# Another order for a pair's work in a fused attention and expert kernel

## The diff under test

- TensorE's projection of pair i+2's first tile is cut in two (queries and keys, then values) and placed between the last three score items of pair i+1 instead of behind them. VectorE makes the low part of that tile's input ahead of the maximum of item 3.
- The turned second norm of pair i-1 is split: its first part comes before the transposed scores, its second behind two of them. ScalarE copies the parts out before the first two exponentials.
- The embedding of pair i+2 comes behind transposed item 3; the router's counts come behind the embedding (before, behind a projection). VectorE does both rotary steps before the first norm's moments of pair i+2.
- The banks of the projections, the embedding and the router are exchanged between X and PV for most pairs, and with that the waits at the start of the weighted sums: the first half now waits for the third tile's rotary step and values.
- GpSimd scatters the token numbers of pair i-1 behind the first norm of pair i+2, and, but for the last pair, waits for the weighted sums of pair i first.

```diff
@@ -408,15 +408,21 @@
-        logit_cols, count_cols = X[:, 1, 256:256 + 3 * E], X[:, 1, 288:288 + 4 * E]
+        def logit_cols(p):
+            return (X if p == PAIRS - 1 else PV)[:, 1, 256:256 + 3 * E]
+        def count_cols(p):
+            return (X if p == PAIRS - 1 else PV)[:, 1, 288:288 + 4 * E]
...
-            return (PV, PV if p else SC[0], X)[t]
+            return (PV, X, PV)[t] if p else (PV, SC[0], X)[t]
...
-            return (PV if p == 1 else X)[0:PR, 0, 0:D]
+            return (PV if p else X)[0:PR, 0, 0:D]
@@ -621,12 +627,15 @@
                     low_x2(i - 1)
-                    scatter_ids(i - 1, 13)
                 if i + 1 < PAIRS:
...
                     first_norm(i + 2)
+                if i:
+                    if i + 1 < PAIRS:
+                        pool.wait_ge(pv_ready.sem, pv_ready.at(i, 2))
+                    scatter_ids(i - 1, 13)
                 if i == PAIRS - 1:
@@ -744,8 +753,9 @@
-            def turned_x2(i):
-                for k, (tiles, bank) in enumerate(((slice(0, 2), X[:, 0, :]), (slice(2, 3), X[:, 1, 0:256]))):
+            def turned_x2(i, parts=range(2)):
+                for k in parts:
+                    tiles, bank = ((slice(0, 2), X[:, 0, :]), (slice(2, 3), X[:, 1, 0:256]))[k]
                     act.wait_ge(x2_turned.sem, x2_turned.at(i, k + 1))
@@ -781,31 +791,30 @@
                                ).then_inc(mT_ready.sem, 1)
-                exponentials(i, range(0, 2))
+                if i:
+                    turned_x2(i - 1, range(0, 1))
+                exponentials(i, range(0, 1))
+                if i:
+                    turned_x2(i - 1, range(1, 2))
+                exponentials(i, range(1, 2))
                 if following:
                     high_pack(i + 1, 0)
-                if i:
-                    turned_x2(i - 1)
                 exponentials(i, range(2, 3))
                     high_x2(i - 1)
-                exponentials(i, range(3, 4))
+                exponentials(i, range(3, 5))
                 if following:
                     values(i + 1, 1)
-                exponentials(i, range(4, 5))
+                    high_pack(i + 1, 1)
+                    values(i + 1, 2)
+                exponentials(i, range(5, 8))
                 if following:
-                    values(i + 1, 2)
-                exponentials(i, range(5, 6))
-                if following:
-                    high_pack(i + 1, 1)
-                exponentials(i, range(6, 8))
+                    high_pack(i + 1, 2)
...
                     evict_odd(i)
-                if 0 <= i < PAIRS - 1:
-                    high_pack(i + 1, 2)
                 if i < PAIRS - 1:
@@ -1093,13 +1102,16 @@
                     embedding(i + 2)
+                elif following:
+                    rotary(i + 1, 1)
                 if i:
                 if i + 2 < PAIRS:
+                    rotary(i + 1, 1)
+                if following:
+                    rotary(i + 1, 2)
+                if i + 2 < PAIRS:
                     first_moments(i + 2)
-                if following:
-                    rotary(i + 1, 1)
-                    rotary(i + 1, 2)
@@ -1142,12 +1154,10 @@
                     moments(i, h[i], stats2, mv2, ln2)
-                if following:
-                    maxima(i + 1, range(3, 4))
                 if i + 2 < PAIRS:
                 if following:
-                    maxima(i + 1, range(4, 7))
+                    maxima(i + 1, range(3, 7))
@@ -1298,8 +1308,8 @@
                 pe.sem_inc(passed.sem, 1)
-                if i == 1:
-                    pe.wait_ge(rope.sem, rope.at(0, 3))
+                if i:
+                    pe.wait_ge(rope.sem, rope.at(i - 1, 3))
                 for c in range(KP):
@@ -1334,20 +1344,26 @@
                         pe.wait_ge(oT_ready.sem, oT_ready.at(i - 2, 3))
-                elif t == 1 and i:
+                elif t == 2 and i:
                     pe.wait_ge(rope.sem, rope.at(i, 3))
-                elif t == 2 and i and i + 1 < PAIRS:
-                    pe.wait_ge(emb_added.sem, emb_added.at(i + 1, 2))
-                bank = proj_banks(i, t)
-                split_product(bank[:, 0, :], tokens(xT, t),
+                    if i + 1 < PAIRS:
+                        pe.wait_ge(emb_added.sem, emb_added.at(i + 1, 2))
+                split_product(proj_banks(i, t)[:, 0, :], tokens(xT, t),
                               [(wq_h[:, c, 0:2 * D], wq_l[:, c, 0:2 * D]) for c in range(2)]).then_inc(qkv_ready.sem, 1)
-                if t == 1 and i:
+            def value_rows(i, t):
+                if t == 2 and i:
                     pe.wait_ge(v_ready.sem, v_ready.at(i, 1))
-                if t == 2 and i > 1:
-                    pe.wait_ge(route.sem, route.at(i - 2, 9))
-                split_product(bank[:, 1, 0:D], tokens(xT, t),
+                    if i > 1:
+                        pe.wait_ge(route.sem, route.at(i - 2, 9))
+                split_product(proj_banks(i, t)[:, 1, 0:D], tokens(xT, t),
                               [(wq_h[:, c, 2 * D:3 * D], wq_l[:, c, 2 * D:3 * D]) for c in range(2)]
                               ).then_inc(qkv_ready.sem, 1)
+            def project(i, t):
+                queries_keys(i, t)
+                value_rows(i, t)
@@ -1420,23 +1436,24 @@
-            def turn_x2(i):
+            def turn_x2(i, parts):
                     pe.wait_ge(h1_ready.sem, h1_ready.at(i, 2))
-                for t in range(2):
-                    pe.wait_ge(xn2_done.sem, xn2_done.at(i, t + 1))
-                    ins = turn_rows(X[:, 0, :], xn2, t, D * t)
-                ins.then_inc(x2_turned.sem, 1)
-                pe.wait_ge(xn2_done.sem, xn2_done.at(i, 3))
-                turn_rows(X[:, 1, :], xn2, 2, 0).then_inc(x2_turned.sem, 1)
+                for k in parts:
+                    for t in (range(0, 2), range(2, 3))[k]:
+                        pe.wait_ge(xn2_done.sem, xn2_done.at(i, t + 1))
+                        ins = turn_rows(X[:, k, :], xn2, t, D * (t % 2))
+                    ins.then_inc(x2_turned.sem, 1)
...
                 pe.wait_ge(x2T_ready.sem, x2T_ready.at(i, 2))
+                if i + 2 < PAIRS:
+                    pe.wait_ge(v_ready.sem, v_ready.at(i + 2, 1))
                 for t in range(3):
                     for c in range(2):
-                        ins = pe.matmul(logit_cols[:, E * t:E * t + E], x2T[:, t, c, :], rw_sb[:, c, :], start=(c == 0), stop=(c == 1))
+                        ins = pe.matmul(logit_cols(i)[:, E * t:E * t + E], x2T[:, t, c, :], rw_sb[:, c, :], start=(c == 0), stop=(c == 1))
                 ins.then_inc(logits_ready.sem, 1)
@@ -1484,11 +1501,12 @@
                 ins.then_inc(negm_turned.sem, 1)
-                pe.wait_ge(mT_ready.sem, mT_ready.at(i, 2))
...
                 for n in items:
+                    if n == 0:
+                        pe.wait_ge(mT_ready.sem, mT_ready.at(i, 2))
                     if n < 2:
@@ -1541,9 +1559,9 @@
                     if i + 1 < PAIRS:
-                        pe.wait_ge(rope.sem, rope.at(i + 1, 6 + 3 * u))
-                        pe.wait_ge(v_ready.sem, v_ready.at(i + 1, 2 + u))
-                    elif u:
+                        pe.wait_ge(rope.sem, rope.at(i + 1, 9 - 3 * u))
+                        pe.wait_ge(v_ready.sem, v_ready.at(i + 1, 3 - u))
+                    elif u == 0:
                         pe.wait_ge(route.sem, route.at(i - 1, 9))
@@ -1563,20 +1581,26 @@
                 turn_maxima(i)
+                if i:
+                    turn_x2(i - 1, range(0, 1))
                 turned_scores(i, range(0, 2))
                 if i:
-                    turn_x2(i - 1)
+                    turn_x2(i - 1, range(1, 2))
                 turned_scores(i, range(2, 3))
                     route_logits(i - 1)
+                turned_scores(i, range(3, 4))
                 if i + 2 < PAIRS:
                     embed(i + 2)
-                turned_scores(i, range(3, 4))
-                if following:
+                    if i:
+                        route_counts(i - 1)
+                    turned_scores(i, range(4, 5))
                     project(i + 1, 1)
-                if i:
+                else:
+                    turned_scores(i, range(4, 5))
+                    if following:
+                        project(i + 1, 1)
                     route_counts(i - 1)
-                turned_scores(i, range(4, 5))
                 if following:
@@ -1629,9 +1653,15 @@
                 if following:
-                    scores(i + 1, [4, 5, 6])
+                    scores(i + 1, [4])
                 if i + 2 < PAIRS:
-                    project(i + 2, 0)
+                    queries_keys(i + 2, 0)
+                if following:
+                    scores(i + 1, [5])
+                if i + 2 < PAIRS:
+                    value_rows(i + 2, 0)
+                if following:
+                    scores(i + 1, [6])
```

(12 more changed lines are left out.)

## The computation

```python
h = _L0_tok_ref(x, ...)                       # patches @ w.T + b, class token, + pos
h = jnp.concatenate([h, txt], axis=1)
h = h + _L0_attn_ref(_layernorm(h), W_qkv, W_o)
h = h + _L0_ffn_ref(_layernorm(h), ...)
...
# attention
Q, K = (apply_rope(Q), apply_rope(K))
scores = jnp.where(causal, einsum('bhqd,bhkd->bhqk', Q, K) / sqrt(d_k), -inf)
out = einsum('bhqk,bhkd->bhqd', softmax(scores), V)
...
# experts
logits = x @ router_w + router_b
top1 = jnp.argmax(softmax(logits), axis=-1)
for i in range(E):
    a, g = split(x @ w1[i] + b1[i])
    y = (a * sigmoid(g)) @ w2[i] + b2[i]
    out = out + where(top1 == i, y, 0)
```

## Where the time went without the edit

| | |
|---|---|
| median of 3 runs | 366.15 us (365.61 to 371.93) |
| the profiled execution's own time, its span | 369.23 us, 367.0 us |
| PE busy | 286.9 us (78%) |
| PE weight loads | 229.9 us (63%) |
| DVE busy | 200.6 us (55%) |
| ACT busy | 142.0 us (39%) |
| POOL busy | 157.9 us (43%) |
| PE, share of the chain that ended last | 70% |
| the four pairs, about 47 to 200 us | the expert loop, about 200 to 367 us |

### Profiler output for the unedited kernel

How to read it: one execution, slowest core, us unless ns; L and a number is a source line. 1 busy time by engine, 2 the same in 40 slices (tenths; PEclk the granted TensorE clock), 3 DMA queues, 4 the chain that set the end, 5 groups by cost and what they waited for, 6 DMA issues and landing times.

```text
span 367.0 us, 9024 instructions
## 1 busy us (share of the span) xinstructions
PE 286.9 (78%) x3260; PEld 229.9 (63%) x3261; DVE 200.6 (55%) x444; ACT 142.0 (39%) x250; POOL 157.9 (43%) x182
## 2 busy tenths in 40 slices
PE   3208868996795967987676567999999999999940
PEld 2104645783564835675465456998989889898930
DVE  5264796578355693658532443746647474574300
ACT  1012525641634516463352132544627364462300
POOL 6034621165313651430441432665647546574352
PEclk9756999996899898899568855999999999999985
DMA  6665201001010010101035840158778787833111
GB/s 186 224 202 199 79 14 36 4 5 34 3 40 2 2 39 2 37 4 35 6 92 188 263 156 4 36 162 277 218 254 245 233 272 211 257 112 91 45 38 27
DMA packets 30607, 39.78 MB, mean 108 GB/s; under 512 B 6688, under 2 KB 19782, under 8 KB 30571
## 3 DMA queue, kind: packets, MB, share of 16 engines
q10 hardware_dynamic: 13598, 18.36, 16.1%
q1 hardware_dynamic: 13708, 15.55, 13.8%
q0 software_dynamic: 3264, 5.39, 5.3%
HBM read 35.24 MB, written 4.46 MB: 108 GB/s over the span
## 4 chain that ended last, share of the span: by engine, by line
PE 70%; DVE 10%; issue 6%; DMA 5%; ACT 4%; POOL 2%; ACTq 1%; POOLq 0%; DVEq 0%
PE SC L1291 20%; PE PV L1694 7%; PE X L1694 7%; PE PV L1291 6%; DVE smax L1020 4%; DMA pos_sb<-in_pos 4%; PE SC L1365 3%; PE SC L1518 2%; PE X L1607 2%; PE X L1291 2%; PE X L1439 2%; PE X L1306 2%; PE PV L1550 2%; ACT w_raw L827 1%; PE SC L1523 1%
## 5 line engine op out<-in xcount | busy, mean ns | idle before, releaser
L1291 PE MATMUL SC<-w_emb_hl,w_hi 128*128 128x208 f16 x512 | 71.9, 258 | 2.2 <-issue 2.2
L1291 PE MATMUL SC<-w_emb_hl,w_lo 128*128 128x208 f16 x256 | 66.1, 258 | 0.0
L1291 PEld LDWEIGHTS SC<-w_emb_hl,w_hi 128*128 128x128 f16 x512 | 49.2, 100 | 4.2 <-issue 2.6
L857 ACT ACTIVATE w_emb_hl<-SC,b_gate 128x208 f32<-128x208 f32 x64 | 27.6, 431 | 53.2 <-PE SC L1291 53.2
L1256 DVE SCALAR_TENSOR_TENSOR w_lo<-w_raw,w_hi 128x1024 f16<-128x1024 f32 x28 | 34.4, 1228 | 9.6 <-ACT w_hi L878 9.6
L590 POOL TENSOR_TENSOR pack<-qk,pack 128x256 f16<-128x256 f32 x24 | 15.7, 676 | 53.4 <-ACT pack L733 53.4
L1694 PE MATMUL PV<-w_raw,u 128*104 128x256 f32 x128 | 38.5, 382 | 0.0
L1229 DVE SCALAR_TENSOR_TENSOR u<-SC,b_lin,w_emb_hl 128x208 f32<-128x208 f32 x64 | 26.0, 429 | 22.4 <-ACT w_emb_hl L857 22.2
L1694 PE MATMUL X<-w_raw,u 128*104 128x256 f32 x128 | 38.1, 379 | 0.0
L1020 DVE TENSOR_REDUCE smax<-SC 128x8 f32<-128x1024 f32 (+2 forms) x28 | 31.4, 1152 | 4.4 <-PE SC L1400 4.3
L688 POOL DMA_INDIRECT out<-O,idx_out x16 | 25.3, 1580 | 11.6 <-issue 11.3
(11 more groups left out here) (205 smaller groups left out, 598.1 us busy)
## 6 DMA issues: line engine op xcount, KB each, us to landing
w_raw<-in_w ACTq DMA_DIRECT2D x64, 256.0 KB
w_raw<-in_w SPq DMA_DIRECT2D x32, 256.0 KB
patch_sb<-in_patches SPq DMA_DIRECT2D x4, 303.0 KB, 3.5
rows_h<-h SPq DMA_DIRECT2D x8, 128.0 KB
rows_x<-x_hl SPq DMA_DIRECT2D x8, 128.0 KB
w_emb_hl<-in_w_emb ACTq DMA_DIRECT2D x3, 256.0 KB, 4.7
w_raw<-in_w_qkv SPq DMA_DIRECT2D x1, 768.0 KB, 12.9
h<-in_txt SPq DMA_DIRECT2D x8, 91.0 KB
```

Of the source, the lines that this page charges most:

```text
L857: act.activation(sigm[:, k % 2, :], up_banks[k % 4][:, TT:2 * TT], ACT.Sigmoid, scale=1 / WS, bias=b1_gate[u][:, k:k + 1]).then_inc(sig_do ...
L1291: ins = pe.matmul(dst, a, b, start=(n == 0), stop=(n == len(terms) - 1))
```

## Forecast, written ahead of the run

Inside the four pairs TensorE was taken to lead the chain, with holes waiting for maxima and lower-clock stretches behind them. Gains of 4 + 3 + 2 + 3 less 2 us gave 10 us: 356.5 us, range 350.5 to 362.5 us.

## Timing with the edit

Faster: a run takes 3.5% less time than it did.

| | kernel before | changed kernel |
|---|---|---|
| median | 368.12 us of 4 runs (365.61 to 371.93) | 354.96 us of 4 runs (352.38 to 356.0) |
| ratio of the times | | 0.9654, 95% interval 0.9551 to 0.9757 |
| span of the profiled execution | 367.0 us | 353.0 us |
| PE busy | 286.9 us | 280.4 us |
| the last pair's weighted sums begin at | 192.9 us | 176.5 us |

The change made the kernel 3.5% faster. The kernel before was run once more beside the changed one, so its median has moved from that of its first three runs. The medians differ by 13.2 us and the two profiles by 14.0 us, but the kernel before's run of 371.93 us and its profiled execution (369.23 us, mean granted clock 0.877 against 0.892) are slow runs, and over the fast runs alone, by which the ratio goes, the means differ by 12.7 us.

The account below looks back on a forecast made before the run.

Parts of the forecast that it names:

- strongest way to a slower kernel: Stops only move into the outputs' stage, rotary wait costs 2 us or more in three pairs, holes stay: near 371 us.
- The projection between the last scores, 4 us: Pair i+2's projection fills TensorE's waits for maxima; maxima turned about 1.6 us sooner for pairs 1 and 2, 1 for 0.
- The router's wait, 3 us: TensorE stands still 3.4 us for the copied norm; turning the norm ahead of the scores takes back 3 us.
- the clock behind the waits, 2 us: Embedding took 4.08 us behind waits, 2.77 us in an unbroken stretch; fewer holes give 2 us over two pairs.
- The stops in the weighted sums, 3 us: Scatters hold up TensorE's instruction fetch, a 4.9 us stop in the weighted sums; moved to the next stage, 3 us back.
- The new waits, 2 us: Weighted sums' first half waits for the third tile's rotary step, exponentials stand behind the norm's copies: 2 us lost.
- the expert loop follows unchanged, and only starts sooner: After the four pairs, the expert loop was expected to stay unchanged and only start sooner.

## Afterwards

### Why the prediction was right, and where it was not

The prediction was 356.5 us and the time 354.96 us; a gain of 10 us was forecast and one of 13.2 us measured by the medians. The direction and the total were right; the parts were not all what they were taken for, and that the total came so close is in part luck: a term of 4 us failed, and 3 to 3.4 us that were in no term stood in for it. (The case given as the strongest way to a slower kernel was put near 371 us; its own terms, stops that only move and three waits of 2 us on top of 366.15 us, give 372 us or more.)

**The main cause of the gain is the second norm turned ahead of the transposed scores, with its copies ahead of the exponentials.** With that alone put back, the kernel took 362.8 us and not 354.96 us, and 7.8 of the 13.2 us were gone. Beside the rest of the change the late norm costs more than it did before (the attention stages of pairs 1 and 2 took 20.3 and 17.3 us with it, 19.0 and 16.1 us in the kernel before), so 7.8 us is what the changed kernel loses without this step; what the step would bring to the kernel before by itself was not run. With the scatters and the projection both put back, so that the new order inside the attention stage stood alone, the kernel took 360.25 us, a ratio of 0.9816 (0.9734 to 0.9897). The second cause is the place of the scatters: with them alone put back the changed kernel took 359.45 us, 4.5 us more, and moved alone in the kernel before they brought about 4 us. The cut projection is no cause of the total that the runs can show: with it put back the kernel took 356.26 us, with a ratio to the kernel before of 0.9639 (0.9589 to 0.9689) against 0.9654 (0.9551 to 0.9757). Cut alone in the kernel before, it gave a ratio of 0.9934 (0.9873 to 0.9994), or 0.2 to 4.7 us.

**The projection between the last scores, 4 us: this step failed.** It said that TensorE's waits for the maxima could hold the projection of the next pair but one, and that everything behind would come so much sooner. In its own stage that held: with only the projection put back in the changed kernel the outputs' stages of pairs 0 and 1 took 20.1 and 19.6 us, and cut it let them take 18.1 us each, at a clock of 1.00 and not 0.85 and 0.92. But against that same kernel the stage at the start was 1.1 us longer, where the cut projection waits 1.0 us for VectorE's low part, and the attention stages of pairs 0, 1 and 2 were 0.7, 0.9 and 1.1 us longer, at a clock of 0.88, 0.89 and 0.88 and not 1.00, 0.97 and 0.99. The projection had filled the time in which VectorE makes the negated maxima; cut and moved ahead, it leaves TensorE a hole of 1.6 us there, and the first 3.9 us of the attention stage of pair 1 ran nearly all at 1.2 GHz behind it. A gain read from one stage was taken for a gain of the chain, while the start and the clock of the next stages paid for it.

**The router's wait, 3 us, and the clock behind the waits, 2 us: right behind this wait, and too small.** There the mechanism was the one foreseen: the router waited 3.4 us for the copied norm, and the embedding behind it ran mostly at the lower clock, 4.08 us and not 2.77 us. The two terms together were sized at 5 us, and without the early norm the changed kernel loses 7.8 us. Left out were the wait for the turned maxima, which the turned norm fills as well (2.8 us with the norm late, 0.7 us with it early), and the lower clock of the router's own products (2.55 us with the norm late, 1.44 us with it early). The clock as a whole did not go the way the term has it: in the attention stages of pairs 1 and 2 it was 0.91 and 0.89 before and 0.89 and 0.88 after; it rose in the outputs' stages, from 0.83 and 0.84 to 1.00.

**The stops in the weighted sums, 3 us: right, and somewhat more.** The prediction held that the scatters slow the fetch of TensorE's instructions. At the same point of pair 1 a fetch with a scatter beside it took 3.3 us of a DMA engine in the kernel before, 3.7 us in the changed kernel with the scatters put back, and 1.2 us with them moved; while the long ones were under way TensorE stopped for 3.5 and 2.9 us. With the scatters alone moved in the kernel before, the stops of pairs 1 and 2 went (the weighted sums took 3.9 and 3.4 us, not 7.4 and 4.8 us), and the kernel gained about 4 us (2 to 6 us by the interval). One thing that the size left out is the clock behind a stop: in the changed kernel with the scatters at the old place the next outputs' stage took 20.9 us, and 18.1 us with them moved. Not all of the 4.5 us is the stop, as 3.1 us of that kernel's longer profile lie on the way to the experts, behind a transfer that is taken up below. The last pair's scatters stayed where they were, and its stop shrank from 2.7 to 1.5 us all the same; why is open. The Trainium skill (DMA: Bandwidth & Descriptors, Queues, rings and completion order) says that each DMA engine takes turns between the queues that have work for it, a packet at a time; no run here shows the turns themselves, and the turns alone do not give the size: a scatter's 32 packets took 0.4 us of a DMA engine in all (2.4% of one microsecond on 16 engines), and the fetch got over 2 us longer. What stretches it is open.

**The new waits, 2 us: such a cost was there, but not where it was put.** The profile of the changed kernel has no wait of the weighted sums for a rotary step. What was lost lies elsewhere. The attention stage of pair 0 got 0.9 us longer, at a clock of 0.88 and not 1.00, and 0.7 us of that went when only the projection was put back. And "the expert loop follows unchanged, and only starts sooner" was not so: of the 16.4 us gained up to the last pair's weighted sums 2.4 us were given back, 0.9 us on the way to the experts and 1.5 us in the loop.

The way to the experts, from the last pair's weighted sums to the first expert product, can be read from the traces, but was not tested by a run of its own. The timeline of POOL in the changed kernel, with the last gather of rows for the first expert and the last pair's norm behind it:

```profile
191.78 1.10 POOL L607 DMA_INDIRECT w_emb_hl<-rows_x,idx_early  x1 [0.30 <-issue]
192.93 0.27 POOL L547 TENSOR_SCALAR rstd<-mv 128x3 f32<-128x3 f32 x1
```

VectorE's moments were complete at 190.0 us, and the norm began 3 us later, behind the gather. In the kernel before the gather ended at 207.4 us and the norm began at 208.9 us, right behind the moments. So the moments came 18.7 us sooner and the gather's end only 14.5 us: a pair that ends sooner meets a gather that does not end as much sooner. The gather follows the last scatters, which landed in 6.5 us beside the loading of the weights, against 3.3 us in pair 1. The landing also differs from kernel to kernel: the last of these scatters took 6.8 us in the changed kernel, where this way took 30.9 us, and 9.3 to 9.8 us in the three kernels with the scatters, the projection or both put back, where it took 33.8 to 34.3 us. So some 3 us between two of these kernels can lie in this one transfer; what sets it is open.

**Not foreseen, and not split up further:** the attention stage of pair 3 took 11.4 us and not 14.8 us (14.4 us in two further kernels that leave this stage as it was). It stayed short with the norm turned late (11.2 us) and with the scatters and the projection put back (10.2 us), so this part of the gain, 3 to 3.4 us in the profile, comes from the rest of the order inside the stage (counts, banks, waits). Which of them it is stays open.

### What to carry to other kernels

- Size a wait together with what stands behind it: the same products run at the lower clock after a hole. Here the embedding behind the router's wait took 4.1 to 4.3 us and not 2.8 us. But a stage brought to full clock can be paid for by the next one, so count from one fixed point of the program to a late one, and put back one part at a time.
- A stop without a releaser in a dense run of small matmuls is worth a look at the instruction queue in the DMA view. Scattered DMAs issued just ahead of it can be moved to a stage with fewer instructions per microsecond.
- Before counting on a gain at the end, find what joins there from another chain: here a gather behind the last scatters took back part of the gain.

### What the runs showed of the hardware

- In the eight traces, from 45 to 186 us, 101 of 118 packets of the instruction queue (16 KB each) took 0.9 to 1.5 us of a DMA engine. The other 17 took 1.9 to 4.1 us, and each of them began beside the small packets of a GpSimd scatter or at most some 3 us behind them; a few packets as near to a scatter stayed short (1.0 to 1.5 us). A scatter's 32 packets took only 0.4 us themselves. TensorE stopped for 3.5 us beside a long fetch in the weighted sums (137 matmuls in 3.5 us of work) and not at all beside one of 4.1 us in the outputs' stage (some 190 in 18 us); that the density decides is argued from this, not tested.
- The granted clock moved from stage to stage in opposite ways. With TensorE's holes in the outputs' stages it was 0.85 there and 0.97 in the attention stage behind; with the holes filled, 1.00 and 0.89. TensorE was busy in all 16.13 us of that attention stage of the changed kernel, and yet its first 3.9 us ran at a clock of 0.56, nearly all at 1.2 and not at 2.4 GHz: the low stretch came behind a hole of 1.6 us at the end of the stage before, which itself was granted 1.00 throughout. A stage's mean clock can so be the price of the stage ahead of it.
